# Routed expert blocks reordered: rows of the first part before rows of a later part, and part of the combine moved beside the last 16 blocks

### What does this kernel compute?

```python
# x: (64, 64, 128), ctx_1024: (64, 64, 128)
x = x + tanh(g_xattn) * xattn(layernorm(x), ctx_1024)   # xattn: Q + tril(K K^T) Q per sequence
x_flat = layernorm(x).reshape(4096, 128)
shared = silu(x_flat @ shared_w1.T) @ shared_w2.T
top_k_gates, top_k_idx = top_k(x_flat @ gate_w.T, 2)
top_k_gates = softmax(top_k_gates, axis=1)
# of every token only its two experts count
selected = sum over its 2 experts e of gate[e] * (silu(x_flat @ experts_w1[e].T) @ experts_w2[e].T)
x = x + tanh(g_ffn) * (shared + selected)
```

### What does the change do?

PARTS is 2. The first part holds both choices of groups 0 to 3 and the first choices of groups 4 to 7 (48 scatters); the second part, the second choices of groups 4 to 7 (16 scatters), follows behind the first part in each expert's region. Blocks are taken in the order: the first 40, which hold rows of the first part alone; mixed ones and the rest of the first part, up to number 54; and the last 16, with rows of the second part alone. The first blocks are loaded after 48 scatters. GpSimd issues 12 of the 16 others behind those, and 4 between result scatters. The tables of block addresses are made in two pieces, for blocks 0 to 39 and 40 to 70. The gates travel with the rows and are applied when ScalarE copies a block's result out of PSUM. Results of both choices of groups 0 to 3 and of first choices of groups 4 to 7 are loaded from block 58 on, groups 0 to 3 are added and stored there, and 4 loads, 4 additions and 4 stores are left for the end. The last four units of the shared feed-forward come behind the first two up multiplications. The rows hold the token's number in place of the choice's, so results lie in two halves of the result tensor.

```diff
+    PARTS = 2
+    GB = 4
+    PART_TILES = (TILES + GB * G, (GROUPS - GB) * G)
+    KINDS = 3
+    SEGMENTS = KINDS * E
     USED = (K * T + E * (P - 1)) // P
+    FULL = PART_TILES[0] - E
+    FIRST_DONE = PART_TILES[0] + E - 1
+    SPARE = USED - K * TILES
...
+    X_SETS = 3
     T_AHEAD = 5
+    HELD = 12
+    COMBINE_AT = FIRST_DONE + 3
...
+            def load_x(s):
+                at_least(sp, xT_psum, s - X_SETS + 1)
+                at_least(sp, gap_done, s - X_SETS + 1)
+                for i, b in enumerate(sets[s]):
+                    j = s % X_SETS * SET + i
+                    sp.reg_load(row_reg[i % 2], row_at[0:1, b:b + 1])
+                    at = sp.snap(row_reg[i % 2], min_val=0, max_val=E * REGION + (SPARE - 1) * P)
+                    sp.dma_start(x_ring[:, j], x_dram[ds(at, P), :]).then_inc(x_loaded[j], 16)
+            def y_complete(until):
+                for j in range(Y_RING):
+                    sp.wait_ge(scattered[j], 16 * len(range(j, until, Y_RING)))
+            def load_y(k, g):
+                sp.dma_start((kT, nT)[k][:, group(g)], y_by_token[k][:, group(g)]).then_inc(y_loaded[k][g], 16)
+            def store(g):
+                sp.wait_ge(out_done, g + 1)
+                sp.dma_start(outP[:, group(g)], xres[:, group(g)]).then_inc(stored, 16)
+            sp.wait_ge(tables_done, 1)
+            for b in range(SET):
                 load_w1(b)
-            sp.wait_ge(padded_out, 16 * (E + 1))
-            sp.wait_ge(x_scattered, 16 * CHOICES)
-            for b in range(X_RING):
-                load_x(b)
+            sp.wait_ge(x_scattered[0], 16 * PART_TILES[0])
+            load_x(0)
+            for b in range(SET, W_RING):
+                load_w1(b)
+            load_x(1)
+            load_x(2)
+            sp.wait_ge(end_row_done, 1)
+            sp.wait_ge(tables_done, 2)
+            early_y = [(k, g) for g in range(GB) for k in range(K)] + [(0, g) for g in range(GB, GROUPS)]
             for b in range(USED):
                 if b + W_RING < USED:
                     load_w1(b + W_RING)
-                if b + X_RING < USED:
-                    load_x(b + X_RING)
-            sp.wait_ge(shared_done, GROUPS)
-            for j in range(Y_RING):
-                sp.wait_ge(scattered[j], 16 * len(range(j, USED, Y_RING)))
-            for g in range(GROUPS):
-                sp.dma_start(y_in[g].rearrange("p t k d -> p (t k d)"), y_by_token[:, g * K * GW:(g + 1) * K * GW])\
-                    .then_inc(y_loaded[g], 16)
-            for g in range(GROUPS):
-                sp.wait_ge(out_done, g + 1)
-                sp.dma_start(outP[:, group(g)], xres[:, group(g)]).then_inc(stored, 16)
+                if b < E:
+                    fill_end(b)
+                if b in set_from and set_from[b] + X_SETS < SETS:
+                    if sets[set_from[b] + X_SETS][0] == FULL:
+                        sp.wait_ge(padded_out, 16 * (E + 1))
+                        sp.wait_ge(x_scattered[1], 16 * PART_TILES[1])
+                    load_x(set_from[b] + X_SETS)
+                if b == COMBINE_AT:
+                    sp.wait_ge(shared_done, GROUPS)
+                    y_complete(FIRST_DONE)
+                if b >= COMBINE_AT:
+                    for k, g in early_y[2 * (b - COMBINE_AT):2 * (b - COMBINE_AT + 1)]:
+                        load_y(k, g)
+                if 0 <= b - COMBINE_AT - 6 < GB:
+                    store(b - COMBINE_AT - 6)
...
+            y_complete(USED)
+            for g in range(GB, GROUPS):
+                load_y(1, g)
+            for g in range(GB, GROUPS):
+                store(g)
...
+                for i, (t, k) in enumerate([(t, k) for t in range(G) for k in range(K) if part_of(g, k) == 0]):
+                    scatter_x(g, t, k)
+                    if i % 2 == 1:
+                        pause()
+            later = [(g, t) for g in range(GB, GROUPS) for t in range(G)]
+            pool.wait_ge(slots_done, GROUPS + 1)
+            for i, (g, t) in enumerate(later[:HELD]):
+                scatter_x(g, t, 1)
+                if i % 2 == 1:
+                    pause()
...
+                if b % 4 == 3 and HELD + b // 4 < len(later):
+                    g, t = later[HELD + b // 4]
+                    scatter_x(g, t, 1)
...
+            def set_gates(s):
+                act.wait_ge(gap_done, s + 1)
+                cols = slice(sets[s][0], last_of(s))
+                act.activation(tanh_gap[:, cols], gap[:, cols], ACT.Tanh, scale=0.5).then_inc(gate_done, 1)
+                act.wait_ge(gate_done, 2 * s + 1)
+                act.activation(gate[:, cols], tanh_gap[:, cols], ACT.Identity, bias=half_g[:, :], scale=half_g[:, :])\
+                    .then_inc(gate_done, 1)
...
                 at_least(act, scattered[b % Y_RING], 16 * (b // Y_RING))
-                act.activation(y[:, b % Y_RING], ps_y[b % 2][:, 0:D], ACT.Copy).then_inc(y_done, 1)
+                act.wait_ge(gate_done, 2 * (set_of[b] + 1))
+                act.activation(y[:, b % Y_RING], ps_y[b % 2][:, 0:D], ACT.Copy, scale=gate[:, b:b + 1]).then_inc(y_done, 1)
             for b in range(UP_AHEAD):
                 silu(b)
+            after_units(range(UNITS * GROUPS, UNITS * (GROUPS + 1)))
             for b in range(USED):
+                if b in set_from:
+                    set_gates(set_from[b])
                 if b + UP_AHEAD < USED:
...
+                if g < GB:
+                    chained(dve.tensor_tensor(counted[:, j, 0:E, 1:].rearrange("p e t -> p t e"), pick[:, g, :, 0], pick[:, g, :, 1],
+                                              ALU.add))
+                else:
+                    chained(dve.tensor_copy(counted[:, j, :, 1:].rearrange("p e t -> p t e"),
+                                            pick[:, g].rearrange("p t k e -> p t (k e)")))
...
+                    dve.tensor_reduce(slot[:, tiles, 0], placed[:, :, 0, :], AX, ALU.max).then_inc(slots_done, 1)
+                    chained(dve.tensor_reduce(second_at[:, (g - GB) * G:(g - GB + 1) * G], placed[:, :, 1, :], AX, ALU.max))
...
+            def place_second():
+                chained(dve.tensor_tensor(offset_at[:, :, :], pick[:, GB:, :, 1, :].rearrange("p g t e -> p (g t) e"),
+                                          count[:, 0:E].unsqueeze(1).to_broadcast([P, (GROUPS - GB) * G, E]), ALU.mult))
+                chained(dve.tensor_reduce(offset[:, :], offset_at[:, :, :], AX, ALU.add))
+                dve.tensor_tensor(slot[:, GB * G:, 1], second_at[:, :], offset[:, :], ALU.add).then_inc(slots_done, 1)
...
+            def look_up(lo, hi, segments):
+                used = hi - lo
+                cells = used * segments
+                as_table = lambda t: t[:, 0:cells].rearrange("p (b s) -> p b s", s=segments)
+                chained(dve.tensor_tensor(as_table(passed), upto[:, 0:segments].unsqueeze(1).to_broadcast([P, used, segments]),
+                                          block_start[:, lo:hi].unsqueeze(2).to_broadcast([P, used, segments]), ALU.is_le))
+                chained(dve.tensor_tensor(as_table(steps), as_table(passed),
+                                          expert_step[:, 0:segments].unsqueeze(1).to_broadcast([P, used, segments]), ALU.mult))
+                chained(dve.tensor_reduce(expert_of[:, lo:hi], as_table(steps), AX, ALU.add))
+                chained(dve.tensor_tensor(as_table(gained), as_table(passed)[0:1],
+                                          gain[0:1, 0:segments].unsqueeze(1).to_broadcast([1, used, segments]), ALU.mult))
+                chained(dve.tensor_reduce(row_f[:, lo:hi], as_table(gained), AX, ALU.add))
+                chained(dve.tensor_tensor(row_at[:, lo:hi], row_f[:, lo:hi], block_start[0:1, lo:hi], ALU.add))
+                dve.tensor_scalar(weight_at[:, lo:hi], expert_of[0:1, lo:hi], float(E - 1), float(H), ALU.min, ALU.mult)\
                     .then_inc(tables_done, 1)
+            def tables_full():
+                chained(dve.tensor_copy(rows_i[:, 0:E], count[:, 0:E]))
+                whole_blocks(slice(0, E))
+                chained(dve.tensor_scalar(gain[:, 0:E], rows[:, 0:E], -1.0, float(REGION), ALU.mult, ALU.add))
+                chained(dve.tensor_tensor_scan(upto[:, 0:E], ones_s[:, 0:E], rows[:, 0:E], 0.0, ALU.mult, ALU.add))
+                look_up(0, FULL, E)
+            def tables_rest():
+                meet, end = slice(E, 2 * E), slice(2 * E, 3 * E)
+                chained(dve.tensor_tensor(count[:, E:], count[:, 0:E], count[:, E:], ALU.add))
+                dve.tensor_tensor(end_row[:, :], count[0:1, E:], region_row[0:1, 0:E], ALU.add).then_inc(end_row_done, 1)
+                chained(dve.tensor_scalar(rows_i[:, E:], count[:, :], float(P - 1), None, ALU.add))
+                whole_blocks(slice(E, SEGMENTS))
+                chained(dve.tensor_copy(length[:, 0:E], rows[:, 0:E]))
+                chained(dve.tensor_tensor(length[:, E:], rows[:, E:], rows[:, 0:2 * E], ALU.subtract))
```

(148 more changed lines are left out.)

163 lines of the change are left out of this document (70 added, 93 removed).

### What does the profiler show before the change?

How to read it: one execution, slowest core, us unless ns; L and a number is a source line. 1 busy time by engine, 2 the same in 40 slices (tenths; PEclk the granted TensorE clock), 3 DMA queues, 4 the chain that set the end, 5 groups by cost and what they waited for, 6 DMA issues and landing times.

```text
span 287.1 us, 6458 instructions
## 1 busy us (share of the span) xinstructions
PE 241.5 (84%) x1805; PEld 212.5 (74%) x1805; DVE 120.3 (42%) x576; ACT 130.3 (45%) x291; POOL 158.2 (55%) x206
## 2 busy tenths in 40 slices
PE   8788699999998997069999999999999999995000
PEld 4546477677775777059999999999999999995000
DVE  2978868888884350012222222221111111120396
ACT  1474525476545443204444444444444444442381
POOL 5676777787777877302544555445544555546000
PEclk9999969999999999659999999999999999999555
DMA  6983111111111148135666667667667667611796
GB/s 202 405 344 96 47 49 41 48 47 51 47 47 40 47 124 266 41 84 164 212 210 211 208 209 221 215 200 216 210 214 213 198 217 208 219 41 37 282 363 243
DMA packets 31473, 46.94 MB, mean 163 GB/s; under 512 B 5344, under 2 KB 16352, under 8 KB 31184
## 3 DMA queue, kind: packets, MB, share of 16 engines
q1 hardware_dynamic: 26112, 35.45, 38.5%
q0 software_dynamic: 4320, 8.99, 9.0%
q10 hardware_dynamic: 1008, 2.10, 1.9%
HBM read 34.43 MB, written 12.09 MB: 162 GB/s over the span
## 4 chain that ended last, share of the span: by engine, by line
PE 53%; POOL 18%; DVE 12%; issue 7%; DMA 5%; ACT 3%; SPq 1%; POOLq 0%; DVEq 0%
PE bank L821 23%; PE bank L831 22%; POOL expert_rows L370 13%; POOL spacer L373 3%; PE bank L807 3%; DMA nT<-y_rows 3%; PE bank L708 2%; ACT n L426 2%; DVE stats L503 2%; PE bank L773 1%; ACT nT L488 1%; DVE xres L685 1%; POOL rstd L331 1%; DVE top_at L567 1%; PE bank L734 1%
## 5 line engine op out<-in xcount | busy, mean ns | idle before, releaser
L391 POOL DMA_INDIRECT y_rows<-y,dest x71 | 68.2, 960 | 78.6 <-ACT y L475 75.7
L821 PE MATMUL bank<-xT,w_ring 128*128 128x128 f32 x568 | 76.7, 279 | 0.8 <-DVE xT L654 0.8
L831 PE MATMUL bank<-w,hT 128*128 x568 | 74.7, 275 | 0.0
L370 POOL DMA_INDIRECT expert_rows<-n,slot x64 | 62.0, 968 | 20.8 <-issue 9.1
L821 PEld LDWEIGHTS bank<-xT,w_ring 128*128 128x128 f32 x568 | 70.7, 196 | 1.1 <-DVE xT L654 1.1
L470 ACT ACTIVATE hT<-bank 128x512 f32<-128x512 f32 x71 | 42.4, 598 | 61.8 <-PE bank L821 61.8
L831 PEld LDWEIGHTS bank<-w,hT 128*128 128x128 f32 x568 | 69.0, 192 | 0.0
L654 DVE COPY xT<-bank 128x512 f32<-128x512 f32 (+1 forms) x18 | 12.3, 685 | 119.5 <-PE bank L807 119.5
L766 PEld LDWEIGHTS bank<-sw,sT 128*128 128x128 f32 x256 | 33.3, 195 | 11.1 <-issue 11.1
L758 PE MATMUL bank<-nT,sw 128*128 128x512 f32 x64 | 34.2, 622 | 0.0
L766 PE MATMUL bank<-sw,sT 128*128 128x128 f32 x256 | 34.2, 280 | 0.0
(11 more groups left out here) (111 smaller groups left out, 221.3 us busy)
## 6 DMA issues: line engine op xcount, KB each, us to landing
w_ring<-in_w1T SPq DMA_DIRECT2D x71, 256.0 KB, 3.3
x_ring<-expert_rows SPq DMA_DIRECT2D x71, 66.0 KB, 2.4
w<-in_w2T SPq DMA_DIRECT2D x2, 1024.0 KB, 15.6
kT<-y_rows SPq DMA_DIRECT2D x4, 512.0 KB, 4.9
nT<-y_rows SPq DMA_DIRECT2D x4, 512.0 KB, 8.4
out<-xres SPq DMA_DIRECT2D x8, 256.0 KB, 4.3
xres<-in_xP SPq DMA_DIRECT2D x3, 512.0 KB, 11.1
kT<-in_ctxT ACTq DMA_DIRECT2D x3, 512.0 KB, 11.7
```

The costliest lines, as they stand in the source:

```text
L370: pool.indirect_dma_start(out=x_dram[:, :], out_offset=bass.IndirectOffsetOnAxis(ap=slot[:, i, k:k + 1], axis=0), in_=n[:, i, :], in_offse ...
L391: pool.indirect_dma_start(out=y_dram[:, :], out_offset=bass.IndirectOffsetOnAxis(ap=dest[:, b:b + 1], axis=0), in_=y[:, j], in_offset=None ...
L821: last = pe.matmul(ps_up[b % UP_SLOTS][:, cols], w1_ring[:, b % W_RING, cols], xT[:, b // SET % 3, b % SET * P:(b % SET + 1) * P], start=T ...
L831: last = pe.matmul(ps_y[b % 2][:, 0:D], hT[:, b % UP_SLOTS, c * P:(c + 1) * P], w2[:, ds(at + c * D, D)], start=(c == 0), stop=(c == HC - 1))
```

### How fast was the old version?

| what | value |
|---|---|
| median time of 3 runs | 287.77 us (286.83 to 291.43) |
| the profiled execution's own time | 288.8 us |
| span of its profile | 287.1 us |
| busy over the span | TensorE 241.5, GpSimd 158.2, ScalarE 130.3, VectorE 120.3 us |
| 40 to 70 us | TensorE 28.83 of 30 us, VectorE 25.99, clock 0.96 to 1.00 of full speed |
| 110 to 120 us, 120 to 130 us | TensorE 3.36 and 6.19 of 10 us, granted clock 0.82 and 0.50 |
| 130 to 200 us | TensorE 70.00 of 70 us, clock 1.00, DMA busy 0.67, 209 GB/s |
| 263 to 287 us | TensorE 0.00 of 24 us, DMA busy 0.74, 271 GB/s (up to about 418 while the results load) |
| issue of 6 weight loads by SyncE | 4.57 us, from 106.91 |
| silu of a block, copy of a block's result on ScalarE | 0.60 us, 0.28 us |

### What happened to the run time?

New time over old: 0.955, so faster.

| | kernel before | changed kernel |
|---|---|---|
| median time | 288.72 us (286.83 to 291.53, 10 runs) | 275.59 us (274.07 to 277.40, 10 runs) |
| ratio | | 0.955 (95% interval 0.950 to 0.960) |
| span of the profile | 287.1 us | 274.9 us |
| last slots of the routing ready | 94.40 us | 101.66 us |
| second set of rows transposed | 130.26 us | 123.83 us |

The change makes the kernel 13.1 us faster, where 23 were forecast. The blocks end at the same time as before; all of the gain that the profile shows lies behind them. The rows of times inside the kernel are from one profiled execution of each (288.8 and 276.63 us).

What follows compares the result with a forecast made beforehand. TensorE was taken to bound the block phase, with GpSimd's scatters the limit ahead of it. 287.8 - 11 (ahead of the blocks) - 13 (end) + 1 (traffic beside the last blocks) = 265 us, range 261 to 270.

Steps and rivals of the forecast that it cites:

- the gain ahead of the blocks: Start of the blocks: block work runs as if begun at 115 to 116 instead of 127.5, 11 us less.
- The forecast for the end: After the last block: 1 MB of results left instead of 4, 7.5 us instead of 20.7, 13 us less.
- the traffic beside the blocks: Last blocks: loading and storing 4 MB beside them may cost 1 us.
- VectorE's added work: Routing: slots of the last group, ready near 94.6, come 1 to 2 us later through added work on VectorE.
- the blocks themselves would cost the same: Block phase: TensorE bounds it before and after the change, so blocks cost the same.
- SyncE's issues: Start of the blocks: with these issues counted, the first set arrives near 110.
- 2 us for all of this: Start of the blocks: TensorE waits perhaps 2 us for the transposed rows and keeps its full clock.

### Why the direction was right and the gain ahead of the blocks did not come

**The main cause of the measured gain** is that 3 of the 4 MB of results are loaded, and half of the output is added and stored, beside the last 16 blocks. With that alone put back behind the last block the kernel took 286.76 us, against 275.59 us with it and 288.72 us before the whole change: 11.2 of the 13.1 us. The forecast for the end was right within a microsecond: 13 us were expected, and from TensorE's last block to the end of the span it takes 12.6 us now, where it took 24.9, 12.3 us less. For the traffic beside the blocks 1 us was forecast, and TensorE does wait 0.18 and 0.87 us near 255 and 258 us; but that the sizes agree is partly luck. Those waits vanish when the results are loaded at the end, and they also vanish when the results are loaded beside the blocks as before and only other, small transfers are taken off SyncE's queue (below). They came from a late queue together with the traffic, not from the traffic alone.

**The step that failed** is the gain ahead of the blocks. 11 us were forecast; the blocks ended at 262.3 us, as they had at 262.2 us. TensorE did finish the second transposition 6.4 us earlier (123.83 against 130.26 us), and lost 6.5 us again by its last block. Two things in the forecast were wrong: the size of VectorE's added work, and that the blocks themselves would cost the same.

**VectorE's added work was sized at 1 to 2 us; the last slots came 7.3 us late** (101.66 against 94.40 us). The slots are the rows to which GpSimd scatters the tokens, so they set when the first blocks can be read. VectorE's own busy time from 20 us to the last slots grew by 4.3 us (from 59.3 to 63.6). In the routing loop it is busy 26 of 30 us, and TensorE gets the next group's rows only through it, so the additions show up as idle time of TensorE: 3.5 us from 50 to 75 us against 0.6 before. Then the clock falls: TensorE idled 1.6 of the 4 us from 68 us, and was granted 0.66 and then 0.50 of its clock until about 80 us. The group whose residual is added at 85.86 us came 13.8 us after the one ahead of it, a step that had taken 10.7 us in the kernel before the change: 3.2 of the 7.3 us came in this step. Idle time in one window is a loose measure, though: in the other three profiled kernels with the full VectorE work TensorE idled 1.9 to 2.1 of these 25 us, at a mean granted clock of 0.86 to 0.87, because the half-clock stretch lay near 49 to 57 us there. The time of the last slots is the firmer one. With the gap of the logits written by GpSimd, the copy replaced by a two-input maximum and the second positions reduced once at the end, the slots came at 95.78 us and the kernel took 272.25 us. The work taken out sums to an estimated 3.0 us (2.5 us of copies, 1.4 of gaps and 0.5 of reductions less 1.4 us of maxima, from the rows of the two traces), and the slots came 5.9 us earlier. Of the kernels tried, the four with the full VectorE work have the slots at 100.4 to 101.8 us, and the three with less at 95.8 to 96.7 us, whatever else they change, so this isn't an accident of the clock, which falls to 0.50 in some stretch ahead of 60 us in all of them and in the kernel before.

A part of the added time is not in the count of operations. The new copy of 4 elements a row takes 172 to 464 ns in the changed kernel, where the maximum that had stood there took 166 to 168 ns. The rows of VectorE's operation in the kernel before, then in the changed kernel:

```profile
L583 DVE TENSOR_TENSOR n<-expert x8: 166/167/168, 21.8 to 93.6; 128x4 f32<-128x4 f32 x8
```

```profile
L655 DVE COPY n<-expert x8: 172/311/464, 21.6 to 100.4; 128x4 f32<-128x4 f32 x8
```

(The three numbers are the least, the median and the largest, in ns.) The Trainium skill, "SBUF — State Buffer", section "Who interferes with whom", says that copies, casts and tensor_scalar can take the port pair that VectorE shares with GpSimd, and that one then waits for the other's whole instruction, while a two-input operation has no such mode and meets only GpSimd's reads. The rows agree as far as they go: GpSimd issues scatters through the whole loop, and the copy varies where the maximum does not (with the copy replaced by a maximum, one of its 8 took 241 ns, the others about 167). That the port is what holds it was not tried by itself.

**The forecast said that the blocks cost the same; they didn't, because SyncE's queue fell behind.** SyncE's issues were costed for the first loads only. Each of the 8 expert regions in device memory is padded behind its last row by one transfer, a fill. In the kernel before, SyncE had issued all 8 fills and the first 6 weight loads by 111.5 us, ahead of the blocks. In the changed kernel the fills stand in the loop of the first 8 blocks, among weight and row loads. The weights of block 11 were issued 15.7 us after those of block 6 (139.95 and 124.21 us), where 9.0 us had lain between them in the kernel before: five fills of 0.9 us lie between them now, and 8 row loads instead of 5, because rows are now loaded by fours. When the queue is behind, 4 weights and 4 row loads take it 7.0 us (150.29 to 157.27) and TensorE uses them up in 7.6 us, so it makes good only 0.6 us for every four blocks, and the weights of block 11 came 8 us after their place was free.

TensorE waited 1.51, 0.32 and 1.43 us near 142, 145 and 152 us, and 0.18 and 0.87 us near 255 and 258 us. The chain accounts for the 6.5 us: 3.3 and 1.1 us of these waits, 0.8 us for the second set of transposed rows, and 0.24 us after each of the six waits (1.4 us), where the first 8 matmuls have no predecessors to overlap with. Moving the fills to blocks 8 to 22 on the same queue moved the waits there (3.5 us in sum) and gained nothing (276.28 us). Issuing the same fills from ScalarE removed all five waits while the transfers grew denser: 269.95 us, 5.6 us less than the changed kernel, and 5.5 us less from the second transposition to the last block (133.0 against 138.5 us). That settles it between the two explanations, issue and contention of transfers.

**The sum nearly closes.** With both losses removed the kernel took 266.55 us, 9.0 us less than with them, and 1.5 us from the 265 us forecast. The rest is seen in kind in that kernel's trace: TensorE waits for the first rows and their transposition near 113 to 114 us, runs the next matmuls at half clock, and waits about 0.8 us once more near 122 us. The forecast had 2 us for all of this. How these few us divide was not tried, and the trace is of an execution of 269.08 us, above the median: in it the blocks end 7.3 us earlier than in the kernel before, not 11.

### What carries over to other kernels?

Work moved beside a busy engine is worth what it takes out of the end, and here that was transfers: with 6.3 MB left at the end it took 20.7 us with the scalings beside them and 20.2 us with additions alone. When the start of a phase is moved forward, cost every queue that feeds it over its first blocks, the issuing engine's too: sum its issues for one round (weights, rows, fills) against the time of a round, and see how much of them it has done when the phase begins. And in a loop where one engine is busy nearly nine tenths of the time, a few small operations can cost more than their sum (7.3 us here for 4.3 us of them): they give TensorE idle time, and here a stretch at half clock came behind it.

### What did the runs show of the hardware that was not expected?

- A transfer whose address comes from a register takes SyncE about 0.8 to 0.9 us from one issue to the next, though its row shows 0.33 to 0.37 us (weight load at 139.95, fill at 140.78, weight load at 141.68 us). Result loads, whose addresses are fixed, followed each other every 0.47 us (265.14, 265.61 and 266.09 us, in the kernel with the whole combine at the end). This, not bandwidth, held the weights up from 142 to 153 us: at a DMA share of 0.85 nothing waited.
- TensorE was busy 2.40 of the 4 us from 68 us at a granted clock of 1.00; over the next 4 us the clock was 0.66, from 76 to 80 us 0.50, from 80 to 84 us 0.99. In the kernel with less VectorE work it was busy 2.83 of the same 4 us, and the clock stayed at 1.00 until 84 us.
- In the chain, TensorE's first 8 matmuls after a wait, be it 0.18 or 1.51 us, take 1.13 us instead of 0.89 us. They are hardly slower: in the timeline the same 8 span 1.13 us (at 143.32) and any other 8 span 1.06 us (at 144.29), of which 0.17 us overlap with the 8 ahead of them. That overlap is what a wait of any length costs on top.
